# First layer's attention in one unrolled loop: three single-pass products of parts for every product, query tiles in pairs, output projection by head

## The diff under test

All of the first attention's products become three single-pass products of parts: the rounded part of each operand with the rounded part of the other, and each rounded part with the other's rest. ScalarE writes the rounded parts, and VectorE the rests (GpSimd for the weights). Values are made for two query tiles at once (256 columns), v for two heads at once (256 columns). The output projection of each pair of tiles of each head follows its values by a step or two, in the bank that the projection groups use; its rows are scaled there by the inverse row sums, so that the probabilities are no longer scaled, and GpSimd adds them to x. The gate is multiplied into the output weights; the biases of v and of the output are put into x once, ahead of the loop. The output weights (2 MB) are loaded at the start of the kernel, into the room of the next stage's weights, which are loaded when the last head's output weights have been split. The loop is unrolled. The diff, cut to its core:

```diff
             core.load_early(sp, A, 0)
+            sp.dma_start(core.arena[:, 0:16 * D], A["l0_wo"].rearrange("p h d -> p (h d)")).then_inc(core.wo_in, 16)
...
+    DUOS = STEPS // 2
+    PER = TILES // 2
     SCALE = float(np.float32(HD) ** np.float32(-0.5))
+    PASSES = ((0, 0), (0, 1), (1, 0))
...
+    PLAN = {0: (0, "k1"), 1: (0, "q1"), 2: (0, "v1"), 3: (1, "k0"), 4: (1, "q0"), 5: (0, "v2"), 6: (0, "v3"),
+            8: (1, "k1"), 9: (1, "q1"), 10: (2, "k0"), 11: (2, "q0"), 14: (2, "v0")}
+    groups = [(0, "k0"), (0, "q0"), (0, "v0")]
+    group_at = {}
+    w_uses = [(-1, "group", 0), (-1, "group", 2)]
+    for u in range(STEPS + 3):
+        if u < STEPS:
+            if u % 16 in PLAN:
+                b, what = PLAN[u % 16]
+                if u // 16 * 2 + b < HEADS:
+                    group_at[u] = len(groups)
+                    w_uses.append((u, "group", len(groups)))
+                    groups.append((u // 16 * 2 + b, what))
...
+        probs = ht[:]
+        bv_wide = core.xn[:].rearrange("p a b -> p (a b)").rearrange("p (h d) -> p h d", h=HEADS)
+        kept_out = core.sgn[:].rearrange("p (t d) -> p t d", t=2)
+        h_part = [core.sb(f"h_part{m}", [P, KT, TOKENS], F32R, ctx) for m in range(2)]
+        qk_part = [[core.sb(f"qk_part{b}{m}", [P, 2, KT, HD], F32R, ctx) for m in range(2)] for b in range(2)]
+        wv_part = [core.sb(f"wv_part{m}", [P, KT, 2 * HD], F32R, ctx) for m in range(2)]
+        wo_part = [[core.sb(f"wo_part{b}{m}", [P, D], F32R, ctx) for m in range(2)] for b in range(2)]
+        q = [[core.sb(f"q{b}{m}", [P, TOKENS], F32R, ctx) for m in range(2)] for b in range(2)]
+        k = [[core.sb(f"k{b}{m}", [P, TOKENS], F32R, ctx) for m in range(2)] for b in range(2)]
+        v = [[core.sb(f"v{b}{m}", [P, TILES, HD], F32R, ctx) for m in range(2)] for b in range(3)]
+        pt = [[core.sb(f"pt{b}{m}", [P, TILES, 2 * P], F32R, ctx) for m in range(2)] for b in range(2)]
+        att = [[core.sb(f"att{b}{m}", [P, 2 * P], F32R, ctx) for m in range(2)] for b in range(2)]
...
+            for p in range(HEADS // 2 - 1):
+                sp.wait_ge(qk_rest, 2 * p + 1)
+                sp.dma_start(raw[0][:], A["l0_wqk"][2 * p + 2]).then_inc(raw_in[0], 16)
+                sp.wait_ge(wv_rest, p + 1)
+                sp.dma_start(raw_v, A["l0_wv"][p + 1].rearrange("p (k n) -> p k n", k=KT)).then_inc(raw_v_in, 16)
+                sp.wait_ge(qk_rest, 2 * p + 2)
+                sp.dma_start(raw[1][:], A["l0_wqk"][2 * p + 3]).then_inc(raw_in[1], 16)
+            sp.wait_ge(wo_rest, HEADS)
             core.load_arena(sp, A, 0)
...
+            def bank_free(u, kind, n):
+                at = w_uses.index((u, kind, n))
+                if at > 0:
+                    _, last_kind, last = w_uses[at - 1]
+                    if last_kind == "group":
+                        pe.wait_ge(group_kept, last + 1)
+                    else:
+                        pe.wait_ge(out_kept, 2 * last + 2)
+            def group(u, n):
+                h, what = groups[n]
+                c = int(what[1])
+                bank = group_bank(n)
+                if n != 1:
+                    bank_free(u, "group", n)
+                if what[0] == "v":
+                    pe.wait_ge(wv_rest, h // 2 + 1)
+                    pe.wait_ge(h_rest, c // 2 + 1)
+                    for j in range(2):
+                        t = (2 * c + j) * P
+                        for mh, mw in PASSES:
+                            for kk in range(KT):
+                                last = pe.matmul(bank[:, j * 2 * HD:(j + 1) * 2 * HD], h_part[mh][:, kk, t:t + P],
+                                                 wv_part[mw][:, kk, :], start=(mh + mw + kk == 0),
+                                                 stop=(mh == 1 and kk == KT - 1))
                 else:
+                    pe.wait_ge(qk_rest, h + 1)
+                    pe.wait_ge(h_rest, c + 1)
+                    for mw, mh in PASSES:
+                        for kk in range(KT):
+                            last = pe.matmul(bank, qk_part[h % 2][mw][:, "qk".index(what[0]), kk, :],
+                                             h_part[mh][:, kk, c * BANK:c * BANK + BANK],
+                                             start=(mw + mh + kk == 0), stop=(mw == 1 and kk == KT - 1))
...
+            def scores(u):
+                h, i = u // TILES, u % TILES
+                b = h % 2
+                if u >= 2:
+                    pe.wait_ge(exped, u - 1)
+                if i % 4 == 0:
+                    pe.wait_ge(group_kept, number[h, f"q{i // 4}"] + 1)
                 n = causal_blocks(i) * P
-                for c in range(0, n, BANK):
-                    e = min(n, c + BANK)
-                    pe.matmul(S[s % 2][:, c:e], qt[b][:, i * P:i * P + P], kt[b][:, c:e], start=True, stop=(e < n))
-                pe.matmul(S[s % 2][:, n - P:n], core.ident_bf[:], core.causal_bf[:], start=False,
+                for mq, mk in PASSES:
+                    for c in range(0, n, BANK):
+                        e = min(n, c + BANK)
+                        pe.matmul(S[u % 2][:, c:e], q[b][mq][:, i * P:i * P + P], k[b][mk][:, c:e],
+                                  start=(mq + mk == 0), stop=(mq == 1 and e < n))
+                pe.matmul(S[u % 2][:, n - P:n], core.ident_bf[:], core.causal_bf[:], start=False,
                           stop=True).then_inc(scored, 1)
...
+            def turn(u):
+                i = u % TILES
+                pe.wait_ge(exped, u + 1)
+                for c in range(chunks[u]):
+                    at = before[u] + c
+                    if at >= 2:
+                        pe.wait_ge(turned_kept, at - 1)
                     for j in range(4 * c, min(4 * c + 4, causal_blocks(i))):
+                        last = pe.transpose(T[at % 2][:, j % 4 * P:j % 4 * P + P], probs[:, u % 2, j * P:j * P + P],
                                             core.ident[:])
...
-                    last = pe.matmul(V[:, (i % 4) * P:(i % 4) * P + P], v[b][:, j, :], probs_t[:, s % 2, j, :],
-                                     start=(j == 0), stop=(j == causal_blocks(i) - 1))
...
-                for h in range(HEADS):
-                    last = pe.matmul(S[i % 2][:, 0:D], att[:, h, i * P:i * P + P], wo[:, h, :],
-                                     start=(h == 0), stop=(h == HEADS - 1))
...
+            def values(d, half):
+                h, a = d // PER, d % PER
+                if half == 0:
+                    if d == 0:
+                        pe.wait_ge(bo_added, 1)
+                    else:
+                        pe.wait_ge(att_kept, d)
+                    pe.wait_ge(turned_kept, before[2 * d + 1] + 1)
+                    pe.wait_ge(group_kept, v_number(h, a // 2) + 1)
+                else:
+                    pe.wait_ge(turned_kept, before[2 * d + 2])
+                    pe.wait_ge(group_kept, v_number(h, a) + 1)
+                for j in range((a + 1) * half, (a + 1) * (half + 1)):
+                    at = P if j == 2 * a + 1 else 0
+                    for mv, mp in PASSES:
+                        last = pe.matmul(V[:, at:], v[h % 3][mv][:, j, :], pt[d % 2][mp][:, j, at:],
+                                         start=(j + mv + mp == 0), stop=(mv == 1 and j == 2 * a + 1))
+                if half == 1:
+                    last.then_inc(valued, 1)
+            def out(u, d):
+                h = d // PER
+                pe.wait_ge(att_kept, d + 1)
+                pe.wait_ge(wo_rest, h + 1)
+                bank_free(u, "out", d)
+                for j in range(2):
+                    for ma, mw in PASSES:
+                        last = pe.matmul(W[:, j * D:(j + 1) * D], att[d % 2][ma][:, j * P:j * P + P],
+                                         wo_part[h % 2][mw][:], start=(ma + mw == 0), stop=(ma == 1))
                 last.then_inc(outed, 1)
+            def constants(heads):
+                for h in heads:
+                    last = pe.matmul(ps[:, 6, 0:D], bv_wide[:, h, :], wo[:, h, :], start=(h == 0), stop=(h == HEADS - 1))
...
+            constants(range(0, 6))
+            group(-1, 0)
+            group(-1, 1)
+            constants(range(6, HEADS)).then_inc(constant, 1)
+            scores(0)
+            group(-1, 2)
+            for u in range(STEPS + 3):
+                if u + 1 < STEPS:
+                    scores(u + 1)
+                if u in group_at:
+                    group(u, group_at[u])
+                if u < STEPS:
+                    turn(u)
+                if u >= 2 and u % 2 == 0 and u // 2 - 1 < DUOS:
+                    values(u // 2 - 1, 0)
+                if u >= 3 and u % 2 == 1 and (u - 3) // 2 < DUOS:
+                    values((u - 3) // 2, 1)
+                if u >= 4 and u % 2 == 0:
+                    out(u, (u - 4) // 2)
...
+            def split_qk(h):
+                b = h % 2
+                if h < 2:
+                    act.wait_ge(core.early_in, 16)
```

(194 more changed lines are left out.)

332 lines of the change are left out of this document (118 added, 214 removed).

## What the kernel has to compute

```python
def _L0_attn_ref(query, w_q, b_q, w_k, b_k, w_v, b_v, w_o, b_o):
    q = (query @ w_q + b_q).reshape(B_, T_, NUM_HEADS, HEAD_SIZE)      # 16 heads of 128
    k = (query @ w_k + b_k).reshape(B_, T_, NUM_HEADS, HEAD_SIZE)
    v = (query @ w_v + b_v).reshape(B_, T_, NUM_HEADS, HEAD_SIZE)
    logits = jnp.einsum('bthd,bThd->bhtT', q, k) * jax.lax.rsqrt(jnp.float32(HEAD_SIZE))
    logits = logits - 10000000000.0 * (1.0 - mask)                      # causal
    weights = jax.nn.softmax(logits, axis=-1)
    attn = jnp.einsum('bhtT,bThd->bthd', weights, v).reshape(B_, T_, NUM_HEADS * HEAD_SIZE)
    return attn @ w_o + b_o
...
h = _layernorm(x, axis=-1) * (1 + ca) + sa
x = x + ga * _L0_attn_ref(h, ...)            # x: (1, 1024, 256)
h = _layernorm(x, axis=-1) * (1 + cb) + sb
x = x + gb * _L0_ffn_ref(h, ...)
```

## The kernel as it stood

| | before |
|---|---|
| median of 3 runs | 1723.95 us |
| the profiled execution's own time | 1718.12 us |
| its span | 1716.5 us |
| TensorE matmuls busy over the span | 1462.5 us (85%) |
| VectorE, ScalarE, GpSimd busy | 1014.4, 549.4, 221.3 us |
| from 200 to 300 us: TensorE, VectorE, ScalarE, GpSimd busy | 99.80, 67.47, 33.32, 3.99 us |
| TensorE's granted clock from 60 to 560 us | 1.00 |

### One profiled run, no edit

One profiled execution on the slowest core, in us unless ns is written; L12 is line 12 of the kernel. 1 busy time (PEld: TensorE's weight loads), 2 busy tenths in 40 slices (PEclk: granted clock), 3 DMA queues, 4 the chain that ended last, 5 costly groups with the idle time before them and its releaser, 6 DMA issues. The chain is left out here.

```text
span 1716.5 us, 23749 instructions
## 1 busy us (share of the span) xinstructions
PE 1462.5 (85%) x8010; PEld 1124.0 (65%) x8010; DVE 1014.4 (59%) x2194; ACT 549.4 (32%) x1252; POOL 221.3 (13%) x341
## 2 busy tenths in 40 slices
PE   6999999999999828508999999998989899898126
PEld 4788887888878617404777777776876466686014
DVE  3676666666672531164878868777244367443795
ACT  3333333333320102104344444443022366422401
POOL 1000000000000061362111111112000000000120
PEclk9999999999999775758999999999989999899657
DMA  4000000000000314502000000000110200001000
GB/s 176 12 19 9 9 18 9 18 9 18 0 20 1 144 35 153 189 14 71 22 7 14 14 1 22 1 1 24 69 56 1 83 1 1 13 1 25 0 0 25
DMA packets 17196, 56.11 MB, mean 33 GB/s; under 512 B 3947, under 2 KB 7867, under 8 KB 15969
## 3 DMA queue, kind: packets, MB, share of 16 engines
q1 hardware_dynamic: 10976, 47.96, 8.2%
q0 software_dynamic: 3840, 5.14, 0.9%
q10 hardware_dynamic: 2304, 2.10, 0.4%
HBM read 51.10 MB, written 9.44 MB: 35 GB/s over the span
## 5 line engine op out<-in xcount | busy, mean ns | idle before, releaser
L555 ACT ACTIVATE arena<-acc,nmax 128x128 f32<-128x128 f32 (+7 forms) x128 | 94.9, 742 | 280.0 <-DVE nmax L632 260.0
L477 PE MATMUL acc<-arena,v 128*128 128x128 f32 x1152 | 149.3, 275 | 0.0
L632 DVE TENSOR_REDUCE nmax<-acc 128x1 f32<-128x128 f32 (+7 forms) x128 | 96.8, 756 | 85.8 <-PE acc L456 84.2
L477 PEld LDWEIGHTS acc<-arena,v 128*128 128x128 f32 x1152 | 143.1, 192 | 5.0 <-issue 0.2
L455 PE MATMUL acc<-kt,arena 128*128 128x512 f32 (+3 forms) x384 | 145.2, 487 | 0.0
L180 ACT ACTIVATE ht<-acc,modc 128x128 f32<-128x128 f32 x128 | 49.8, 454 | 273.3 <-PE acc L170 273.0
L1422 PE MATMUL acc<-v,xn 128*128 128x256 f32 x576 | 134.8, 379 | 0.3 <-ACT o L1527 0.3
L1520 ACT ACTIVATE arena<-acc,nmax 128x256 f32<-128x256 f32 (+7 forms) x128 | 94.4, 740 | 107.8 <-DVE nmax L1639 107.2
L1422 PEld LDWEIGHTS acc<-v,xn 128*128 128x128 f32 x576 | 108.1, 190 | 15.8 <-ACT o L1527 0.5
L1392 PE MATMUL acc<-k,wmod 128*128 128x512 f32 (+3 forms) x288 | 109.0, 499 | 4.3 <-ACT arena L1520 2.4
L1639 DVE TENSOR_REDUCE nmax<-acc 128x1 f32<-128x256 f32 (+7 forms) x128 | 94.9, 754 | 28.1 <-PE acc L1393 21.7
(11 more groups left out here) (334 smaller groups left out, 2856.3 us busy)
## 6 DMA issues: line engine op xcount, KB each, us to landing
wexp<-in_l_wexp SPq DMA_DIRECT2D x16, 768.0 KB, 4.9
wmod<-in_wmod SPq DMA_DIRECT2D x4, 1536.0 KB, 7.6
early<-in_l_wqkv SPq DMA_DIRECT2D x14, 385.0 KB, 3.1
wo<-in_l_wo SPq DMA_DIRECT2D x2, 2048.0 KB, 8.2
arena<-in_arena SPq DMA_DIRECT2D x1, 3072.0 KB, 12.2
arena<-in_arena SPq DMA_DIRECT2D x1, 2310.0 KB, 8.5
slots_in<-zero SPq DMA_DIRECT2D x4, 512.0 KB, 13.1
rows<-slots_in ACTq DMA_DIRECT2D x16, 128.0 KB, 2.1
```

Source lines behind the costliest of these rows:

```text
L477: last = pe.matmul(V[:, (i % 4) * P:(i % 4) * P + P], v[b][:, j, :], probs_t[:, s % 2, j, :], start=(j == 0), stop=(j == causal_blocks(i) ...
L555: act.activation(probs[:, s % 2, 0:n], S[s % 2][:, 0:n], ACT.Exp, bias=nmax[:, s % 2:s % 2 + 1], accum_out=rsum[:, s % 2:s % 2 + 1]).then_ ...
L632: dve.tensor_reduce(nmax[:, s % 2:s % 2 + 1], S[s % 2][:, 0:n], AX_X, ALU.max, negate=True).then_inc(maxed, 1)
```

## On the chip

Run time went up by 2.5%.

The changed kernel took 1766.18 us (median of 4 runs, 1761.83 to 1771.35) beside 1723.7 us for the kernel before: a ratio of 1.0251, 95% interval 1.0221 to 1.0280. It is 42 us slower. Its profiled execution has a span of 1760.1 us, 43.6 us more than before.

A forecast was written before the change was run, and what follows sets the result against it. TensorE was taken to bound the first attention, about 530 us; 26 to 62 us less work against 30 to 45 us of waits and 8 us of drain left about 15 us of gain: 1708 us, 8 in 10 between 1662 and 1758.

The forecast's parts named there:

- less own work of TensorE (26 to 62 us): First attention: TensorE's work falls from about 33.1 to 29.2 to 31.5 us a head, through single-pass products.
- waits inside the loop (30 to 45 us): First attention's loop: TensorE waits 2 to 3 us a head for ScalarE's copies, VectorE's subtractions and the shared bank.
- 8 us of drain behind the last tile: End of the first attention: some 8 us of drain behind the last tile, set against the gain.
- 24 us of ScalarE a head against 31 of TensorE: First attention: ScalarE's copies and exponentials estimated at 24 us a head, TensorE at about 31, ScalarE in strict order.
- The price by columns: TensorE's products: single-pass about 0.48 ns a column; by columns 3.9 us a head saved, with 30 ns fixed cost 1.6.
- The q and k groups, put as unchanged: First attention's projections: the rounded q and k projections stay as they are, with no saving claimed.
- The way to the other side: First attention: a head takes 35 us and the kernel about 1755 us; slower in all was given 0.37.
- The second reason: First attention's loop: waits chain through ScalarE, one of two reasons given for 35 us a head.
- the first: TensorE: products of 256 columns pay their weight load in full, one of two reasons given for 35 us a head.

## Looking back

### Why the prediction was wrong

The prediction was a gain of 15 us, and the kernel lost 42 us (1766.18 us against 1723.7, ratio 1.0251). It was added up from less own work of TensorE (26 to 62 us), waits inside the loop (30 to 45 us) and 8 us of drain behind the last tile, and nothing for the start. In the traces own work fell by 20.8 us, idle time rose by 58.3 us, and the start took 7.4 us more. Step by step:

- **The waits were sized too small, and they are the main cause of the loss.** In the first attention TensorE's idle time rose from 8.1 to 66.4 us, and the largest part of it is one place in ScalarE's order. The results of the projection groups, of the transposes and of the values are now read twice out of their banks, by ScalarE (the rounded part) and then by VectorE (the rest), and in each step ScalarE came to a projection group's copy only behind the next tile's exponential of up to 1.12 us, for which it first waited idle. The output products need the same bank and waited 44.7 us for groups in the loop. With the copy placed ahead of the exponential and nothing else changed the kernel took 1740.11 us, ratio 1.0116: 26 us of the 42 by the medians. In its trace the stage's idle time fell by 22.4 us and the stage ended 24.3 us earlier.
- **The shared bank alone is not the cause.** With nearly all output products moved to other banks the kernel took 1753.8 us; their 44.7 us of waits for groups vanished, and 36 us came back as waits for the attention's parts and for a scores bank. One v group moved to a step without an output product took away 11.6 us of waits there, and the idle time of the stage fell by 3.5 us. VectorE's second read alone does not explain it either: with banks given free after ScalarE's copy the kernel took 1748.06 us, and 31.4 us of waits for groups stayed ahead of output products. How much that read costs is open, as 36 of VectorE's subtractions were slower in that kernel.
- **"Two to three us of waits a head, 30 to 45 us, and 8 us of drain":** the mechanism was named rightly, with its places, and the size was too small. The loop showed 57.2 us of idle time, 3.6 us a head, and the drain 9.2 us. The estimate compared sums of busy time (24 us of ScalarE a head against 31 of TensorE), and the wait comes from the order: ScalarE was busy only 60% of the time from 200 to 300 us.
- **The terms do not add up to the forecast.** The middle of 26 to 62 us is 44, and the middle of 30 to 45 with the 8 of drain is 45.5: by its own terms the prediction came to a loss of 1.5 us. The gain of about 15 us needed both terms well on the good side of their middles.
- **"TensorE's own work falls by 26 to 62 us":** it fell by 20.8 us, 1.3 us a head, so this term was too large even at its lower end; against its middle it is off by 23 us, more than the waits are (13 us). The price by columns held for wide products: six output products of 256 columns took 0.72 us (604.94 to 605.66), 120 ns each, 0.47 ns a column. For narrow ones it did not hold: three products of 128 columns took 0.29 us (362.96 to 363.25), 97 ns each where 0.47 ns a column would be 60, and those of the values 102 ns on average. Three of those take 0.31 us where the two f32 passes before took 0.22, so the last block of each pair of tiles loses time. Each wait also empties TensorE: nine value products took 1.31 us ahead of a waiting output product (359.75 to 362.17, less 1.11 of idle time), and 1.14 us in the kernel with the copy first, where it did not wait (309.57 to 310.71). That is 0.17 us at each of 37 waits, some 6 us that count as work. At 0.47 ns a column the values would have taken 104 us; they took 130.5 (128.8 before). The narrow products explain some 8 us of that and the waits 6; up to 5.1 us of the stage, values and others together, are the three stretches at half clock; the rest is not divided further. The scores gained 16.0 us, v 6.5 and the output products 5.4. The q and k groups, put as unchanged, took 5.4 us more, of which 2.9 are twelve more products behind the third tile's scores.
- **The start was left out of the sum.** The third tile's scores began at 51.11 us instead of 43.75. Without the sixteen products of the biases and the waits for the output weights and the spread biases the kernel took 1758.83 us, 7.4 us less, and these scores began at 45.33 us.
- **The way to the other side** was put as 35 us a head and 1755 us, by weight loads paid in full and by waits that chain through ScalarE. From the third tile's scores to the last tile's the loop did take 542.4 us for 125 steps, 34.7 us a head. The second reason is what happened; the first did not, as 120 ns for 256 columns shows. It was given as the less likely case.

What stays open: the 17.8 us that the kernel with the copy first still loses. In its trace 9.1 us are the start (52.88 us against 43.75) and 11.5 the stage. Its loop still shows about 17 us of waits ahead of output products and 12 us ahead of transposes, and no run joined the remedies. A kernel with the output products of all but the last head left out still waited 37.3 us for the copies of transposed probabilities, which suggests that the chain of copies would bind next; no run tried to shorten it.

### What to carry to other kernels

When copies move to an engine that works in order, sum its busy time last: first write down, for each bank, what stands ahead of the copy that frees it. A copy that frees a bank belongs ahead of work that waits for a slow producer, even where the engine is only 60% busy; here that order alone was worth 26 us. A wait moved to another place in a chain of three engines mostly comes back there: moving one group took away 11.6 us of waits, and 3.5 us of idle time went. And add up the middles of the terms before the forecast is written down: here they gave a loss of 1.5 us and not a gain of 15. A change inside one stage is read from that stage's own length, as the rest of the kernel varied by 10 us from one trace to the next.

### What the runs showed of the hardware

- A float32r product of 256 columns follows another one after 120 ns, and one of 512 after 245 ns; three of 128 columns took 97 ns each on average.
- VectorE's subtraction of the transposed parts took 648 ns on average with both operands in SBUF, and 550 ns with one of them in a PSUM bank (192 instructions each, 119.1 against 100.3 us busy). The difference is not in the read as such: 128x256 and 128x384 took 419 and 552 ns against 415 and 548. It is in 36 instructions, all of which ran beside an instruction of GpSimd (for 128 columns 842 ns instead of 283), while 23 of the 156 others also ran beside one and were not slower. With one operand in PSUM none was slow beside GpSimd.
- The granted clock was at one half from 24.09 to 37.74 us in the changed kernel, and from 24.83 to 31.66 in the kernel before. In the changed one TensorE sat idle for 7.29 us of that time, up to 33.92, and the clock rose 3.8 us after products had started again. It fell again at 54.81 us, in a wait of 3.04 us, up to 58.22. There a group of six products of 512 columns stood 2.73 us ahead of the next one, against 1.47 us at full clock. So the late start costs more than its waits.
- Behind 60 us the loop of the kernel before had no stretch at half clock, and neither had that with the copy first; the changed kernel had two of 3.41 us, the one whose banks are free after ScalarE's copy had five, and the one without most output products seven. What sets them off is not shown.
